# Block order, remainder split and routing order of a two-stage mixture-of-experts kernel, and 40 idle products after its first feed-forward

## The diff under test

- `FRONT` goes from 12 to 10: the list is now s0 to s9, then three times two routed and two shared blocks (r0 r1 s10 s11 r2 r3 s12 s13 r4 r5 s14 s15), then r6 to r46.
- `POOL_LO` goes from 8 to 6: the remainders of slots 6 and 7 move from POOL to DVE, at steps 7 and 8. The casts and remainders of all other slots stand at earlier steps.
- On DVE `tables` comes ahead of `experts`, `step(7)` ahead of `shifted`; in stage f `wvb_lo` comes one step earlier.
- On ACT the softmax's exponential comes behind the last `y_out`, not ahead of the last `h_hi`.
- On PE `logits(s, 1)` stands at step 3, `ranks` at 4, both tables at 7.
- In stage f, behind the last down product, PE makes 40 bf16 products of 128x512 into PSUM bank 2, which nobody reads.

```diff
--- before.py
+++ after.py
@@ -51,12 +51,14 @@
 NBP = 48
 NSH = NT * N_SH
 NM = NSH + NB
-FRONT = 12
-ORDER = ([("s", n) for n in range(FRONT)] + [("r", 0), ("r", 1), ("s", 12), ("s", 13), ("r", 2), ("r", 3), ("s", 14), ("s", 15)] +
-         [("r", b) for b in range(4, NB)])
+FRONT = 10
+ORDER = [("s", n) for n in range(FRONT)]
+for u in range((NSH - FRONT) // 2):
+    ORDER += [("r", 2 * u), ("r", 2 * u + 1), ("s", FRONT + 2 * u), ("s", FRONT + 2 * u + 1)]
+ORDER += [("r", b) for b in range(NSH - FRONT, NB)]
 AT = {item: j for j, item in enumerate(ORDER)}
 N_W = N_SH + NE
-POOL_LO = 8
+POOL_LO = 6
 XG_RING = 4
 YB_RING = 4
 TILE_ROWS = TOPK * P + TOPK
@@ -829,15 +831,16 @@
                 step(5)
                 hot(1)
                 step(6)
+                tables()
                 experts()
-                tables()
+                step(7)
                 shifted()
-                for j in range(7, NM):
+                for j in range(8, NM):
                     step(j)
-                if s == "f":
-                    dve.wait_ge(sem("b_wv_hi"), 1)
-                    v.tensor_tensor(wvb_lo[:, :, :], wvb[:, :, :], wvb_hi[:, :, :].bitcast(F32),
-                                    ALU.subtract).then_inc(sem("b_wv_lo"), 1)
+                    if s == "f" and j == NM - 2:
+                        dve.wait_ge(sem("b_wv_hi"), 1)
+                        v.tensor_tensor(wvb_lo[:, :, :], wvb[:, :, :], wvb_hi[:, :, :].bitcast(F32),
+                                        ALU.subtract).then_inc(sem("b_wv_lo"), 1)
                 dve.wait_ge(sem(f"{s}_ex"), since(s, "ex") + 1)
                 link(v.tensor_reduce(csum[:, :], ex[:, :, :], AX.X, ALU.add))
                 link(v.reciprocal(cinv[:, :], csum[:, :]))
@@ -1310,9 +1313,6 @@
                         x_hi(ORDER[j + 2][1])
                     if j + 1 < NM:
                         silu(j + 1)
-                    if j + 1 == NM:
-                        act.wait_ge(sem(f"{s}_shifted"), since(s, "shifted") + 1)
-                        s_.activation(ex[:, :, :], ex[:, :, :], ACT.Exp).then_inc(sem(f"{s}_ex"), 1)
                     h_hi(j)
                     if j == 1:
                         norm(s, 1, ACC[before][1])
@@ -1328,6 +1328,8 @@
                         elif j == NM - 3:
                             w_hi_b(0)
                 y_out(NB - 1)
+                act.wait_ge(sem(f"{s}_shifted"), since(s, "shifted") + 1)
+                s_.activation(ex[:, :, :], ex[:, :, :], ACT.Exp).then_inc(sem(f"{s}_ex"), 1)
 
             ffn("f", "a")
 
@@ -1743,13 +1745,12 @@
                 for j in range(NM):
                     if j == 2:
                         norm(s, 1, ACC[before][1])
+                    elif j == 3:
+                        logits(s, 1)
                     elif j == 4:
-                        logits(s, 1)
-                    elif j == 5:
                         ranks()
                     elif j == 7:
                         table(0)
-                    elif j == 8:
                         table(1)
                     if j + 2 < NM and ORDER[j + 2][0] == "r":
                         turn_x(ORDER[j + 2][1])
@@ -1760,6 +1761,9 @@
                         down(j - 1)
                 down(NM - 1)
                 if s == "f":
+                    for n in range(40):
+                        t_.matmul(ps[:, 2, :].rearrange("p (a b) -> p a b", a=4), idb[:, :],
+                                  idb[:, :].unsqueeze(1).broadcast_to([P, 4, P]), start=True, stop=True)
                     norm("b", 0, ACC["f"][1])
 
             ffn("f", "a")
@@ -1995,9 +1999,9 @@
 
 CB_SIZE = 2848 + 2 * P
 CF_SIZE = 282 + NBP
-ACT_HI = {0: (2,), 2: (3,), 4: (4,), 6: (5,), 8: (6,), 9: (7,), 12: (8,), 14: (9,), 16: (10,), 17: (11,),
-          19: (12,), 20: (13,), 22: (14,), 23: (15,), 25: (16,), 26: (17,)}
-DVE_LO = {13: (8,), 15: (9,), 17: (10,), 18: (11,), 20: (12,), 21: (13,), 23: (14,), 24: (15,), 26: (16,), 27: (17,)}
+ACT_HI = {0: (2,), 1: (3,), 2: (4,), 3: (5,), 5: (6,), 7: (7,), 9: (8,), 10: (9,), 12: (10,), 13: (11,), 15: (12,), 16: (13,),
+          18: (14,), 19: (15,), 22: (16,), 23: (17,)}
+DVE_LO = {7: (6,), 8: (7,), 10: (8,), 11: (9,), 13: (10,), 14: (11,), 16: (12,), 17: (13,), 19: (14,), 20: (15,), 23: (16,), 24: (17,)}
 
 FIRST_PIECES = (0, 2, 1, 3, 4, 5)
 FIRST_BANKS = (4, 5, 3, 4, 7, 5)
```

## The program it belongs to

```python
x = x + attn_a(layernorm(x))   # 16 heads of 128, window of 64, rotary, low-rank terms; has its own residual
x = x + ffn(layernorm(x))      # "stage f" below
x = x + attn_b(layernorm(x))   # 32 query heads, 8 key heads of 64, causal
x = x + ffn(layernorm(x))      # "stage g" below, the same weights

def ffn(h):                    # 16 experts, top 4, inner width 176, and a shared expert of width 352
    scores = softmax(h @ gate_w.T); w, idx = top_k(scores, 4); w = w / sum(w)
    y = sum over the 4 chosen experts e of w_e * ((silu(h @ wg[e].T) * (h @ wu[e].T)) @ wd[e].T)
    return y + mlp(h, shared weights)
```

## Baseline

| | us |
|---|---|
| median of 3 runs | 1520.65 |
| the runs | 1520.93, 1513.06, 1520.65 |
| the profiled execution's own time | 1517.63 |
| its span in the trace | 1515.8 |
| stage f, block loop on PE | 391.7 to 587.0 |
| second attention | 607 to 1296 |
| stage g, block loop on PE | 1296.1 to 1491.8 |
| mixing and storing | 1495.5 to 1515.8 |

### Profiler output for the unedited kernel

How to read it: one execution, slowest core, us unless ns; L and a number is a source line. 1 busy time by engine, 2 the same in 40 slices (tenths; PEclk the granted TensorE clock), 3 DMA queues, 4 the chain that set the end, 5 groups by cost and what they waited for, 6 DMA issues and landing times.

```text
span 1515.8 us, 28468 instructions
## 1 busy us (share of the span) xinstructions
PE 1306.7 (86%) x8066; PEld 1100.9 (73%) x8066; DVE 1032.8 (68%) x2536; ACT 852.6 (56%) x2102; POOL 865.5 (57%) x760
## 2 busy tenths in 40 slices
PE   5999999999777993759899999899999989768983
PEld 3888888888767883537777777677777769667872
DVE  5676666657547544438888888788888867547544
ACT  1444444454326542238787877687787866226542
POOL 3555555531335774257877777778687721235772
PEclk8999999999869997769999999999999999779996
DMA  3000000002325336121222222222222202326335
GB/s 114 26 26 26 26 25 25 16 27 67 108 85 174 113 102 226 40 57 34 65 58 70 60 57 54 57 55 56 57 53 50 50 16 75 122 71 195 102 103 180
DMA packets 52271, 110.72 MB, mean 73 GB/s; under 512 B 11616, under 2 KB 21408, under 8 KB 51872
## 3 DMA queue, kind: packets, MB, share of 16 engines
q1 hardware_dynamic: 40992, 82.22, 18.9%
q0 software_dynamic: 9024, 24.65, 5.5%
q10 hardware_dynamic: 2112, 2.10, 0.4%
HBM read 64.11 MB, written 15.47 MB: 52 GB/s over the span
## 4 chain that ended last, share of the span: by engine, by line
PE 40%; issue 20%; POOL 18%; DVE 12%; DMA 5%; ACT 3%; POOLq 0%; SPq 0%; DVEq 0%; ACTq 0%
PE ps L1463 26%; PE ps L1618 7%; POOL pb_odd L1102 4%; POOL yt L1102 3%; DMA raw_w<-in_wx 3%; POOL rb L1087 2%; PE ps L1826 2%; POOL z L1102 2%; DVE rb L545 2%; DVE x_res L855 2%; POOL ra L1091 1%; POOL pb_low L1102 1%; DMA xg<-zbuf,gidx 1%; PE ps L1716 1%; PE ps L1550 1%
## 5 line engine op out<-in xcount | busy, mean ns | idle before, releaser
L914 DVE TENSOR_TENSOR pt_lo<-ps,pt_hi 128x512 fp32r<-128x512 f32 (+3 forms) x384 | 205.3, 549 | 52.4 <-ACT pt_hi L1382 46.2
L1463 PE MATMUL ps<-kh,qh 128*128 128x512 f32 (+3 forms) x768 | 203.1, 374 | 20.9 <-DMA qh<-qt_hi 9.0
L1382 ACT CAST pt_hi<-ps 128x512 fp32r<-128x512 f32 (+3 forms) x384 | 178.8, 482 | 56.4 <-PE ps L1826 48.5
L899 DVE TENSOR_REDUCE nmb<-ps 128x1 f32<-128x1024 f32 (+7 forms) x256 | 191.9, 750 | 27.1 <-PE ps L1463 26.0
L1463 PEld LDWEIGHTS ps<-kh,qh 128*128 128x128 f32 x768 | 131.2, 195 | 44.1 <-issue 12.8
L1463 PE MATMUL ps<-pt_hi,vst 128*128 128x512 f32 (+3 forms) x384 | 155.8, 406 | 1.6 <-DVE ra L879 1.6
L1041 POOL DMA_INDIRECT xg<-zbuf,gidx x94 | 99.6, 1060 | 58.4 <-PE ps L1688 23.0
L1463 PE MATMUL ps<-pt_lo,vst 128*128 128x512 f32 (+3 forms) x384 | 132.2, 348 | 0.0
L1179 ACT ACTIVATE pa<-sma,nmax 128x192 f32<-128x192 f32 x128 | 57.3, 449 | 129.4 <-DVE nmax L582 105.2
L1006 POOL TENSOR_TENSOR pa<-pa,rinv 128x384 f32<-128x384 f32 x64 | 52.9, 827 | 130.6 <-DVE rinv L590 130.6
L1463 PE MATMUL ps<-w_ex,gx_hi 128*128 x376 | 102.4, 355 | 18.6 <-issue 17.7
(11 more groups left out here) (223 smaller groups left out, 4206.8 us busy)
## 6 DMA issues: line engine op xcount, KB each, us to landing
raw_w<-in_wx SPq DMA_DIRECT2D x36, 608.0 KB
rb<-raw SPq DMA_DIRECT2D x192, 64.0 KB, 2.0
yg<-ybuf SPq DMA_DIRECT2D x8, 1024.0 KB, 8.0
qh<-qt_hi SPq DMA_DIRECT2D x64, 128.0 KB, 2.3
qh<-qt_lo SPq DMA_DIRECT2D x64, 128.0 KB, 2.4
wa<-in_wa SPq DMA_DIRECT2D x16, 384.0 KB, 3.0
wb<-in_wb SPq DMA_DIRECT2D x8, 384.0 KB, 3.3
wo_a<-in_wo_a SPq DMA_DIRECT2D x16, 128.0 KB, 2.0
```

The costliest lines, as they stand in the source:

```text
L899: v.tensor_reduce(nmb[:, par, i:i + 1], ps[:, b:b + 2, :].rearrange("p b k -> p (b k)")[:, 0:P * (t + 1)], AX.X, ALU.max, negate=True).the ...
L914: v.tensor_tensor(pt_lo[:, s % 3, at], ps[:, 4 + s % 2, at], pt_hi[:, s % 3, at].bitcast(F32), ALU.subtract).then_inc(sem("b_pt_lo"), 1)
L1382: s_.copy(pt_hi[:, s % 3, at], ps[:, 4 + s % 2, at]).then_inc(sem("b_pt_hi"), 1)
L1463: return t_.matmul(o, l, r, start=start, stop=stop)
```

## Forecast, written ahead of the run

POOL was taken to bound each stage's start (late by 10 us) and its pace after gather 10. Stage f 11.2, stage g 10.4 and exponential 1.5 sum to 23.1 us, giving 1496 us; range 1484 to 1510.

## Timing with the edit

New time over old: 0.986, so faster.

The changed kernel takes 1496.59 us (median of 4 runs, 1493.66 to 1498.40) against 1519.07 for the kernel before, measured beside it (4 runs, 1513.06 to 1520.93): a ratio of 0.986, with a 95% interval of 0.982 to 0.989. That is 22.5 us, where 24.7 were forecast (1520.65 to 1496), and faster by more than 0.5%. The profiled execution has a span of 1494.1 us, 21.7 less than before.

What follows compares the result with a forecast made beforehand.

Steps and rivals of the forecast that it cites:

- Routing: Ahead of the gathers: earlier logits and ranks bring `starts` 3.0 us (stage g 4.4) forward, the second table 3.0 more.
- POOL: Start of stage f: first gather at 427.6, 16.2 us earlier; PE's 8 us wait shrinks to about 2.5.
- Weights: Stage f: load 9, behind DVE's remainders, lands at 441.5; step 20 turns at 467.3; gather 10 at 467.5, 7.5 earlier.
- The page's price of a load: Weight loads: 3.4 us for 608 KB, each 0.6 us sooner; gather 10 some 5 us sooner, sum near 1485.
- The pace after gather 10: Gathers 10 to 46: POOL nearly without gaps, 36 pairs in 94.5 us against 98.1 in stage f.
- Exponential: Stage ends: table load moved behind the last `y_out`, last `h_hi` 0.9 us earlier; 1.5 us in both stages together.
- The products: Behind stage f: 40 idle products end ahead of the transposes, first projection stays cold; 0 us.
- A: First turn to step 20: PE's pace, 2.5 us a step, sets step 20; 6 us earlier per stage, 1484; chance 0.12.
- B: First two projections: the idle products keep the clock up, saving 2.3 us; 1494; chance 0.08.
- C: Early steps: late loads lose the early gain; gain per stage 5 us instead of 10.8, 1508; chance 0.15.
- D: Step 8 to end of loads: clock stays at 1.2 GHz, so slower; 1519, or 1542 if past step 20; chance 0.04.
- E: Start of the gathers: the change fails, POOL waits at something else (copy of z in DRAM); 1518; chance 0.05.

Runs made afterwards that it cites:

- experiment 2: Kernel before, with only the remainders of slots 6 and 7 moved from POOL to DVE, at steps 9 and 10: 1498.74 us, ratio 0.989.
- Experiment 8: Changed kernel with the remainders of slots 6 and 7 back on POOL and slot 7 cast at step 6: 1495.12 us, ratio 0.987.
- experiment 10: Changed kernel with slot 6's remainder back on POOL, slot 7's on DVE, slot 7 cast earlier, slots 8 to 15 two steps earlier: 1489.01 us, ratio 0.982.
- experiment 5: Changed kernel with only half the columns of each weight slot loaded from slot 6 on: 1487.54 us, ratio 0.984.
- experiment 7: Changed kernel with POOL's indirect scatters replaced by plain copies of 128 rows from SP's queue, in block order: 1477.89 us, ratio 0.973.
- Experiment 6: Changed kernel with POOL's indirect scatters replaced by plain copies of 128 rows from ACT's queue, in block order: 1496.44 us, ratio 0.987.
- experiment 3: Kernel before with the new block order and cast steps, POOL still making remainders of slots 6 and 7, old routing: 1509.80 us, ratio 0.996.
- experiment 4: Kernel before with only routing moved on PE: second logits at step 3, ranks at 4, both tables at 7: 1510.72 us, ratio 0.999.
- experiment 11: Changed kernel with 88 instead of 40 idle products and 18 more between transposes and first projection: 1501.98 us, ratio 0.990.
- experiment 1: Changed kernel without the 40 idle products: 1498.65 us, ratio 0.990.

## Afterwards

### Why the prediction was right

**The first gather.** Forecast 427.6, found 428.92, and that with a stage that began 1.5 us earlier; from the stage's start 38.7 instead of 35.9. The step that promised too much is *Routing*. `starts` gained 1.9 us from the stage's start (20.9 to 19.1) instead of 3.0, the indices behind it 2.2 (20.7 to 18.5) instead of 3.1; in stage g the first gather is 1.1 us later than forecast. The remaining 0.7 us lie between the end of `gidx` (428.01) and the gather, 0.9 us where 0.2 were allowed. The mechanism was right in that POOL now waits for the indices (15.20 and 15.13 us). Since experiment 2, with its first gather 4 us later, has gather 10 at the same place, the error is unlikely to have cost anything. What the prediction left out is why POOL was late: it blamed POOL's own work, where 28.6 us of waits for ACT's casts stood behind it. Experiment 8, with all eight remainders on POOL and earlier casts, has the changed kernel's time.

**POOL.** The wait ahead of the first turn was to shrink from 8.03 to about 2.5 us; it is 1.70, at 431.89 (forecast 431.5).

**Weights.** The remainders of slots 6 and 7 were to end at 432.4 and 436.8; they end at 431.5 and 436.4. Slot 9's load was to land at 441.5: its cast begins at 440.98, behind a wait for it. The turn of step 20 was to come at 467.3 and stands at 466.46, gather 10 at 467.12 (forecast 467.5). In stage g it stands 75.2 us behind the start, 2.2 less than forecast. So the distance of 25.7 us between the cast of slot 9 and the turn, taken over from before, fits in stage f (25.5) and less well in stage g (23.2).

That it fits is in part luck, for other runs show that gather 10 doesn't follow slot 9's cast. That cast stands in ACT's timeline, first of experiment 2, then of experiment 10:

```profile
449.76 1.21 ACT L1261 CAST w_ex<-raw_w 128x1216 fp32r<-128x1216 f32 x1
```

```profile
437.16 1.21 ACT L1264 CAST w_ex<-raw_w 128x1216 fp32r<-128x1216 f32 x1 [2.10 <-DMA raw_w<-in_wx]
```

From the stage's start these are 59.1 and 46.1 us, against 50.7 in the changed kernel, and gather 10 stands at 75.0, 75.6 and 76.9. The distance is thus anything from 16 to 30 us. The steps from the first turn to that of step 20 tell more: before and in experiment 2 there are ten (26.1 and 26.7 us in stage f), with the new order twelve (34.6). The new order starts the turns two steps earlier and has two steps more to go, and experiment 2 alone reaches the same gather 10. That loads lengthen those steps is supported by ACT's doubled waits (7.5 to 15.2 us) and by experiment 5, where twelve steps take 30.4 us. Which limit stands at 2.5 us a step there was not tried.

**The page's price of a load.** The estimate by the Trainium skill, "DMA: Bandwidth & Descriptors", the section on the anatomy of one DMA, was 3.4 us for 608 KB (fitted on GpSimd's path; these loads are issued by SP). The trace of the changed kernel has a median of 4.0 us from issue to landing, and 304 KB take 3.0 (experiment 5). By the page's slope half the bytes would save 0.7 us; experiment 5 has 0.9 (3.9 to 3.0). A line through its two medians has 2.1 us fixed, near the page's 2.0, and more per byte. The two sizes belong to different stretches of a stage, so this is a rough comparison.

**The pace after gather 10.** 36 pairs were to take 94.5 us. They take 95.9 in both stages, and 97.3 and 97.0 in the second trace of the same kernel, so this term was 1.4 to 2.8 us too small. Of the 3.4 us above 36 times 2.57, in stage f 1.5 are two waits for a turn (0.85 and 1.22 where a gap of 0.3 is usual) and 1.6 two gathers that took 1.8 us instead of 0.97, all before 476. I had named crowded gathers as the reason for 2 of them; that other transfers are what lengthens a gather wasn't tried. Gather 46 came at 563.03, forecast 562.0. That POOL's pair is the limit was read from gaps of 0.3 us whose releaser is "issue"; experiment 7 shows it. Experiment 6 had seemed to refute it, until ACT's line was read.

**Exponential.** 1.5 us were forecast. From gather 46 to the last down product stage f takes 12.5 us instead of 13.9, stage g 11.6 instead of 13.2, 3.0 together. The table load is gone from ahead of the last `h_hi`. It was not moved by itself, but the other traces fit: experiments 2, 3 and 4, which leave it where it was, take 14.1 to 14.7 and 12.6 to 13.0 us there, and those that move it and keep POOL's scatters 12.5 to 12.9 (once, in experiment 11, 14.3) and 11.6 to 12.5.

**The products.** 0 was forecast, for the reason that PE idles again for 4.9 us before the first projection. They were 8.81 us long, ended ahead of the transposes, and the first product took 0.77 us as before. Experiments 1 and 11 show both halves: taking them away changes nothing, and with more of them, up to the transposes and behind these, the projection finds a clock of 1.00. The 40 run at 1.00 themselves (575.5:584), and the transposes 12.1 us behind them at 0.50 (596.3:598.7). The Trainium skill, "TensorE: Matmul & The Clock Gate", section "Why this matters for your kernels", asks for a TensorE that is kept busy ahead of the work. The traces agree in experiment 11, where that is done, and in the changed kernel, where it isn't.

**The sum.** 11.2 + 10.4 + 1.5 = 23.1 us were forecast against one execution. By the same steps 8.7, 11.4 and 3.0 were found, 1.5 more came ahead of stage f, and 2.6 were lost in the second attention, for which no step of the change answers. That the total came out within 1 us of 1496 is in part luck: stage f gave 2.5 us less than forecast, while stage g gave 1.0 more and the ends of the stages 1.5 more.

**The rivals.** A (PE's pace sets step 20, gather 10 before 463) didn't happen; its 2.5 us a step are seen only with half loads. B was refuted by experiment 1 as the change has it; with the additional products it is right in its mechanism and too large in its price (1.5 us, not 2.3). C (early steps lose to late loads) is seen in kind only: the routing gained 1 us less than forecast up to `starts`, but what that holds up isn't on the path. D: the clock granted in 391:500 is 0.86, against 0.84 before, and 0.90 in 437:490. E: POOL waits for the indices, not for the copy of z.

The range, 1484 to 1510, was wide on both sides for what the rows carried: six positions of stage f, from the first gather to gather 46, came within 1.4 us, though the stage began 1.5 us early.

### What to carry to other kernels

When two engines prepare one start, look which of them ends last, and then what that one waits for. Here the late engine spent 28.6 us waiting for casts that were written late in the order, and moving two remainders away (experiment 2) or writing casts earlier (experiment 8) both turned the order round. Once it is turned, the gain soon ends at the next limit: 4 us more at the first gather brought nothing at gather 10. Then ask what sets the pace *behind* the start: here a queue of 2.57 us per block, visible only as idle gaps of 0.3 us without a releaser, passed on what was gained at gather 10 and would have hidden any further speed of PE's. To free such an engine by an experiment, put its work where nothing waits behind it (SP's queue here), or the test measures the new place.

### What was not expected of the hardware

A plain DMA issued from ACT is short in the record (0.33 us), but with the wait for the copy ahead of it ACT's next cast began 0.55 us later (0.82 instead of 0.27 us behind the copy's start). PE's turns were then 2.44 us apart instead of 2.20 (experiments 6 and 7).

An indirect gather of 128 rows held POOL for 0.97 us in most blocks and for 1.78 us in some (gather 10 of stage f, and that at 471.06); in stage g gather 10 took 0.97. What makes the long ones was not tried.

Taking the scatters out of POOL's loop of 2.57 us per block, by plain copies of 128 rows from SP's queue, ended the stages 6.9 and 9.0 us earlier (experiment 7), though the same number of bytes moves. What cost, then, was POOL's time for them. The copies also write to contiguous rows instead of scattered ones, and that difference was not tried apart.
